# One more matrix product in each slot between the first maximum and the first exponential of a cross attention

**Trace summary.** How to read it: one execution, slowest core, us unless ns; L and a number is a source line. 1 busy time by engine, 2 the same in 40 slices (tenths; PEclk the granted TensorE clock), 3 DMA queues, 4 the chain that set the end, 5 groups by cost and what they waited for, 6 DMA issues and landing times.

```text
span 410.5 us, 4748 instructions; the slowest of 8 cores (394.2 to 410.5 us)
## 1 busy us (share of the span) xinstructions
PE 303.0 (74%) x1592; PEld 177.8 (43%) x1592; DVE 268.2 (65%) x425; ACT 184.3 (45%) x345; POOL 196.0 (48%) x187
## 2 busy tenths in 40 slices
PE   0368975645266878566488989989898699898991
PEld 0256854533234656244244553333333322665860
DVE  1798564253399698856597957768785120398995
ACT  1826323152355455482011166667775399615210
POOL 8745596363099798799512011010311323246572
PEclk9998996897657878676966589999999699999997
DMA  7924997889658974483502132033495200100002
GB/s 196 364 70 104 270 264 182 224 151 290 146 95 204 219 206 126 153 221 111 143 0 64 41 103 77 11 97 104 140 296 183 83 14 29 41 2 1 28 0 77
DMA packets 32871, 52.63 MB, mean 128 GB/s; under 512 B 6817, under 2 KB 14177, under 8 KB 31789
## 3 DMA queue, kind: packets, MB, share of 16 engines
q1 hardware_dynamic: 25711, 39.32, 33.1%
q10 hardware_dynamic: 7136, 13.01, 14.3%
HBM read 32.00 MB, written 7.57 MB: 96 GB/s over the span
## 4 chain that ended last, share of the span: by engine, by line
PE 33%; DVE 21%; DMA 19%; ACT 9%; POOL 7%; issue 6%; SPq 3%; ACTq 1%; POOLq 0%; DVEq 0%
PE bank L1211 6%; PE bank L1179 6%; PE bank L1221 5%; DMA sa_kst<-sa_part_kl 5%; PE bank L1598 3%; ACT xa_prob L1073 3%; PE bank L95 3%; DVE xa_mneg L1261 3%; DMA sa_qst<-sa_mrow 3%; DMA wg_rounded<-fw_mag 3%; DMA xa_craw<-c 3%; DMA xa_den<-inv 3%; SPq L317 3%; PE bank L97 2%; PE bank L96 2%
## 5 line engine op out<-in xcount | busy, mean ns | idle before, releaser
L1261 DVE TENSOR_REDUCE xa_mneg<-bank 128x1 f32<-128x512 f32 x128 | 79.5, 683 | 13.0 <-PE bank L1221 12.8
L1073 ACT ACTIVATE xa_prob<-bank 128x512 f32<-128x512 f32 x128 | 69.2, 604 | 33.9 <-PE bank L1211 31.8
L1396 POOL TENSOR_TENSOR fw_raw<-fw_raw,fw_mag 128x512 f32<-128x512 f32 x48 | 59.1, 1235 | 32.6 <-DVE fw_mag L1412 32.6
L1221 PE MATMUL bank<-xa_kst,xa_qst 63*128 63x512 f32 x128 | 48.5, 510 | 3.9 <-DVE xa_mneg L1261 2.0
L1211 PE MATMUL bank<-xa_qst,xa_kst 64*128 64x512 f32 x128 | 45.1, 503 | 8.1 <-ACT xa_prob L1073 6.2
L1427 ACT ACTIVATE fw_mag<-fw_raw 128x512 bf16<-128x512 f32 x48 | 29.9, 627 | 22.6 <-DMA wg_rounded<-fw_mag 11.2
L1211 PEld LDWEIGHTS bank<-xa_qst,xa_kst 64*128 64x128 f32 x128 | 17.9, 189 | 49.0 <-ACT xa_prob L1073 41.0
L1412 DVE TENSOR_SCALAR fw_mag<-fw_mag 128x512 bf16<-128x512 bf16 x48 | 27.9, 586 | 15.3 <-ACT fw_mag L1427 15.3
L1179 PE MATMUL bank<-xa_prob,xa_v 128*32 128x512 f32 x256 | 35.0, 619 | 0.0
L534 PE MATMUL bank<-sa_qst,sa_kst 97*128 97x256 f32 x64 | 17.4, 367 | 23.7 <-DMA sa_qst<-sa_mrow 20.6
L1534 POOL TENSOR_TENSOR ff_total<-ff_prod,ff_mag 128x512 f32<-128x512 bf16 x16 | 23.4, 1460 | 21.1 <-DVE ff_mag L1627 21.1
(11 more groups left out here) (181 smaller groups left out, 595.0 us busy)
## 6 DMA issues: line engine op xcount, KB each, us to landing
fw_raw<-wg ACTq DMA_DIRECT2D x32, 256.0 KB, 6.7
wg_rounded<-fw_mag SPq DMA_DIRECT2D x32, 128.0 KB, 7.3
fw_raw<-wo ACTq DMA_DIRECT2D x16, 256.0 KB, 3.9
ff_wg<-wg_rounded SPq DMA_DIRECT2D x4, 1024.0 KB, 7.3
xa_kst<-xa_part_k SPq DMA_DIRECT2D x24, 128.0 KB, 3.0
xa_qst<-xa_part_q SPq DMA_DIRECT2D x24, 128.0 KB, 2.7
sa_qst<-sa_part_qh SPq DMA_DIRECT2D x8, 256.0 KB, 5.1
sa_kst<-sa_part_kh SPq DMA_DIRECT2D x8, 256.0 KB, 6.9
```

The costliest lines, as they stand in the source:

```text
L1073: act.activation(prob[place[e]][:, :], banks[eb[e]][:, :], ACT.Exp, scale=X_SCALE)\
L1221: pe.matmul(banks[mb[m]][:, :], qst[u % 3][rows_of, n // 8, t * P:(t + 1) * P], kst[u % 3][rows_of, n // 8, :], start=True, stop=True).the ...
L1261: dve.tensor_reduce(mneg[:, u % 2, column:column + 1], banks[mb[m]][:, :], AX.X, ALU.max, negate=True).then_inc(s_mfree, 1)
L1396: pool.tensor_tensor(raw[:, :], raw[:, :], fmag[i % MADE][:, :], ALU.add).then_inc(s_fs, 1)
```

**Starting point.**

| what | value |
|---|---|
| median time, 3 runs | 409.92 us (406.75 to 415.17) |
| profiled execution, its time | 412.29 us |
| its span on the slowest core (core 3) | 410.5 us (cores: 394.2 to 410.5) |
| granted TensorE clock, mean of the cores | 0.865 to 0.877 |
| busy: TensorE, VectorE, ScalarE, GpSimd | 74%, 65%, 45%, 48% |

**Task.**

```python
x = _layernorm(x + attn(x, ...))          # 16 heads of 32, 256 rows; low-rank updates on the weights
x = _layernorm(x + xattn(x, ctx, ...))    # channels are the 256 rows, 512 positions
x = _layernorm(x + ffn(x, ...))           # 512 -> 2x2048 -> 512, operands rounded to fp8

def xattn(x, c, Wq, bq, Wk, bk, Wv, bv, Wo, bo):      # x, c: (16, 256, 512)
    q = jnp.einsum('oc,bct->bot', Wq, x) + bq[None, :, None]   # k, v likewise from c
    q = q.reshape(B, 16, 16, T)                                # k, v likewise
    p = jax.nn.softmax(jnp.einsum('bhkt,bhks->bhts', q, k) * 0.25, axis=-1)
    out = jnp.einsum('bhts,bhks->bhkt', p, v).reshape(B, 256, T)
    return jnp.einsum('oc,bct->bot', Wo, out) + bo[None, :, None]
```

**Modification.** A function issues one product of wh["q"]'s first 128 columns with its first 512 columns (128 rows each), into bank 0; nobody reads that bank. It waits for the high parts of the weights and for the self attention to be done with bank 0. It is called first in each slot from 25 to 65.

```diff
         last.then_inc(s_bo, 1)

+        def keep_clock():
+
+            wait.wait_ge(s_wh, len(names))
+            left.bank(wait, 0)
+            pe.matmul(banks[0][:, :], wh["q"][:, 0, 0:P], wh["q"].rearrange("p c n -> p (c n)"), start=True, stop=True)
+
         for slot in SLOTS:
             yield
+            if MAX_AT <= slot < EXP_AT:
+                keep_clock()
             if (un := unit(slot, EXP_AT)):
```

**Outcome.** The edit cost 6.8% of the run time.

The kernel with the 41 added products took 438.1 us (434.5 to 443.4) against 408.8 us before, a ratio of 1.068 with a 95% interval of 1.059 to 1.077: 29 us slower, where 408 us was predicted. In the profiled executions the mean granted clock of the cores lies between 0.839 and 0.851, and before between 0.865 and 0.877. Some executions of any kernel are longer while the cores of one die show a lower granted clock than the others; ratios leave them out, and so does the time of the kernel with two added products a slot (426.0 us, without one such execution of 435.2 us).

The account below looks back on a forecast made before the run. VectorE was taken as the floor at 0.60 us a slot. A 1.3 us cost at the low clock against gains of 1.2, 1.2 and about 1 us gave a net gain of 2 us: 408 us, range 401 to 418 us.

Parts of the forecast that it names:

- VectorE as the floor, 0.60 us a slot: Between first maximum and first exponential, VectorE's reduces set the pace at 0.60 us a slot, TensorE's products nearly balanced at 0.61.
- A slot (one added product and one product of a maximum) of 0.86 us at the low level: In the maxima's stretch at clock 0.50, a slot becomes 0.86 us, 0.26 us over VectorE's pace; 0.46 us at high level, hidden.
- The clock would rise and mostly stay: Added products make TensorE's stretch dense until the clock rises; about 5 low-level slots cost 1.3 us, then mostly high.
- The strongest way to the other side, 421 us: Clock stays at 0.50 despite dense TensorE; 41 slots cost 0.26 us each, 11 us; slower by over 2% given 0.15.
- The gains of 1.2 us in the projections: Six query products at 216.98 us fall from 2.6 to 1.4 us; six key products at 234.52 us give another 1.2 us.
- The wait for the self attention to be done with bank 0 costs nothing: The bank 0 wait ends with VectorE's add at 202.90 us and hides behind the normalisation before VectorE's first reduce.

**Why the prediction was wrong.**

The prediction held that the added products would mostly hide under VectorE, and gave 408 us; the kernel took 438.1 us against 408.8. Main cause: the added product uses all 128 rows of TensorE, its neighbours use 63, and at each change between the two the weight load of the next product is no longer hidden. That happens twice in each of 41 slots and, at the clock of 0.50 that held there, makes a slot 1.45 us where it was 0.60. With the added product cut to 64 rows, so that it has its neighbours' shape, the kernel took 411.4 us, a ratio to before of 1.002 (0.997 to 1.006).

- **VectorE as the floor, 0.60 us a slot: right for before.** Its 20 reduces of the maxima followed each other in 12.02 us without a wait. With the added products of 64 rows the pace was 0.64 us at the clock of 0.50, and nothing measurable was lost.
- **A slot (one added product and one product of a maximum) of 0.86 us at the low level: the step that failed.** It took the spacing of products within a projection, 0.43 us, for that of two products of different shapes. Measured was 0.72 us, the 0.43 us of columns and 0.29 us of load. So a slot was 0.85 us over VectorE's pace, not 0.26; 0.58 us of it are the two loads. The price was to be seen before the change: the query's projection, which follows a product of 63 rows, had 0.72 us for its first product in the chain that ended last, and 0.43 us for the next. At the high level it was the same step: 0.86 us a slot, not 0.46, so it could not have hidden there either. The Trainium skill, TensorEngine Tiling (Array Packing), Key Properties, says that a change of tiling mode, unlike one of tile, drains TensorE. This case's trace agrees: each load waits out the running product, 0.44 us, and then takes 0.29 us alone, whereas alternating halves before, and added products of 64 rows, showed no such cost.
- **The clock would rise and mostly stay: failed too.** On the slowest core it fell near 205 us, while products started every 0.43 us at the high level, and stayed at 0.50 for over 50 us with TensorE busy throughout; on the others it was at 0.50 for most of the stretch. With two added products in each slot the clock was 1.00 on all cores from 206 us on, and the kernel took 426.0 us in one run, less than with one.
- **The strongest way to the other side, 421 us: right in kind, wrong in size.** It named the low clock but charged 41 x 0.26 = 11 us. Its example, TensorE at 0.50 from 209 to 221 us before, was not the same load on TensorE: up to 217 us a product started only every 0.60 us, at VectorE's pace. The slots measured give 41 x 0.85 = 35 us. The stretch, from the first maximum to the first exponential, lost 28.4 us on core 3 (29.7 us before, 58.1 us after), because some of its slots ran at the high level (granted clock 0.79 from 230 to 235 us) and the early ones overlap the normalisation that VectorE does first, 2.6 us before. How the loss divides is computed and was not run: with the loads exposed at the high level, a slot is 0.86 us and 41 of them lose 41 x 0.26 = 11 us; the low clock, which the alternation did not lift, adds the rest, some 18 us. With the loads hidden at the low level, two products one after the other are also 0.86 us, and again 11 us. The 29 us need both.
- **The gains of 1.2 us in the projections: did not come.** The projection at 226.93 us still started its products 0.43 us apart.
- **The wait for the self attention to be done with bank 0 costs nothing: held.** On the slowest core the first added product started at 200.50 us, right behind the last product of the self attention.

Three more runs kept all 128 rows. With 64 columns instead of 512 the kernel took 421.3 us, with slots of 1.08 us: the columns left, the two loads stayed. With the same 41 products in groups of four it took 418.3 us, a ratio of 1.022. With two in a slot, at the high level, the second started 0.23 us behind the first, its load hidden. All three fit a price per change of shape, and none a price per product.

What stays open: why the clock stayed low with one added product a slot and high with two. Exposed loads alone do not decide it: with two added products there were two of them in each slot as well, 0.40 of 1.08 us, at a clock of 1.00, and with 64 rows, where loads were hidden, the clock was 0.50 from 206 to 216 us on the slowest core. The runs show which arrangement goes with which level, and no more.

**What to carry to other kernels.**

Before a product is put between others, compare the rows that they occupy in TensorE: the spacing of products may be taken only from a stretch with the same sequence of shapes. A filler product belongs in its neighbours' shape, or in bunches; here the same 41 products cost 29 us spread out, 8 us in fours (418.3 against 410.2), and nothing measurable with 64 rows. And do not count on added work to raise the clock, even where TensorE then has no gap in its records: here it was 0.50 for most of the stretch with one product a slot and 1.00 with two. What a slot costs should be added up at both levels.

**What the runs showed of the hardware.**

- A change between 128 and 63 rows exposes a weight load of 128 columns in full: 0.29 us at a clock of 0.50, 0.20 us at 1.00 (0.43 against 0.23 us between starts). A product of 128 rows and 64 columns between such changes took 0.35 us at 0.50. Where the shape stays the same, 128 rows after 128 or 64 after 63 on the same rows, products of 512 columns started 0.43 us apart at 0.50.
- Products on opposite halves of TensorE (64 rows each) start at the same moment (205.90 and 205.91 us) and share their time: with added products of 64 rows, 41 of them and the 41 of the maxima fit in 30.3 us, at a clock of 0.50 for much of it.
- More work made the kernel faster than less: two added products a slot gave 426.0 us (one run) at a clock of 1.00, one gave 438.1 us, with 0.50 in most of the stretch.
- The granted clock differs between cores that run the same instructions: with the 41 products in groups of four, one core was at 1.00 until 220 us and took 33.8 us for the stretch, another was at 0.50 from 206 to 221 us and took 39.6 us.
